# Token loads, weight splits and the later variances of the first layer norm moved inside the first layer's attention

### What is the reference?

```python
x, ln_g, ln_b, w_qkv, w_out = ...          # x: (1, 4096, 256)
mu = mean(x, -1); var = mean((x - mu) ** 2, -1)
xn = (x - mu) * rsqrt(var + 1e-5) * ln_g + ln_b
qk, v = split(xn @ w_qkv.T, 2)             # 8 heads of 64; qk serves as queries and as keys
# windows of 128 tokens; each attends to itself and to its two neighbours
q, k = rotate_and_scale(qk)                # position factors for query and key
attn = softmax(mask(q @ k.T))
x = layernorm(x + (attn @ v) @ w_out.T)
# then: dense FFN, ALiBi attention of 16 heads, FP4-quantised gated FFN, each with a layer norm
```

### What does the change do?

The first block is gone from the usual path (a smaller one, for tokens alone, is left for the fallback that a flag selects). The attention block now issues the loads: four tiles, the wrapped tile, four tiles, the two halves of `w_qkv`, the first position factors, the masks, the other tiles, `w_out`. VectorE measures nine places (tiles 0 to 7 and the wrapped tile 33) and inverts their roots as before, with ScalarE's Sqrt. The other 25 places are measured in steps 0, 1 and 2, at the end of each step's work on VectorE, and their roots are found by VectorE alone: a guess from a bit shift and three Newton steps. The query and key half of the low weights is computed on VectorE, the value half and `w_out` on GpSimd, and the copy and split of `w_out` take place in steps 0 and 1. The small loads of the identity and of the gain and shift move to GpSimd's queue. The whole weights are kept in the room of the next stage's weights.

```diff
+def invert_root_alone(dve, d, inv_dev):
+    step, var, guess, err = (d[n] for n in ('step', 'var', 'guess', 'err'))
+    dve.wait_ge(step, 1)
+    dve.tensor_scalar(guess[:, :].bitcast(I32), var[:, :].bitcast(I32), 1, None, ALU.arith_shift_right).then_inc(step, 1)
+    dve.wait_ge(step, 2)
+    dve.tensor_scalar(guess[:, :].bitcast(I32), guess[:, :].bitcast(I32), -1.0, ROOT_GUESS, ALU.mult, ALU.add).then_inc(step, 1)
+    for n in range(ROOT_STEPS):                                     # ROOT_STEPS = 3
+        found = inv_dev if n == ROOT_STEPS-1 else guess[:, :]
+        dve.wait_ge(step, 4*n+3)
+        dve.tensor_tensor(err[:, :], guess[:, :], guess[:, :], ALU.mult).then_inc(step, 1)
+        dve.wait_ge(step, 4*n+4)
+        dve.tensor_tensor(err[:, :], err[:, :], var[:, :], ALU.mult).then_inc(step, 1)
+        dve.wait_ge(step, 4*n+5)
+        dve.tensor_scalar(err[:, :], err[:, :], -0.5, 1.5, ALU.mult, ALU.add).then_inc(step, 1)
+        dve.wait_ge(step, 4*n+6)
+        dve.tensor_tensor(found, err[:, :], guess[:, :], ALU.mult).then_inc(step, 1)
+    dve.wait_ge(step, 4*ROOT_STEPS+3)
...
         @block.sync
-            sp.dma_start(ident[:, :], D['ident']).then_inc(ident_loaded, 16)
-            sp.dma_start(gain[:, :], D['gain']).then_inc(scales_loaded, 16)
-            sp.dma_start(shift[:, :], D['shift']).then_inc(scales_loaded, 16)
+            load_tiles(0)
+            sp.dma_start(X[:, TILES+1, :], x[:, TILES-1, :]).then_inc(before_loaded, 16)
+            load_tiles(1)
+            sp.dma_start(whole_qkv[:, :, 0:INNER], w_qkv[:, :, 0:INNER]).then_inc(qk_weights_loaded, 16)
+            sp.dma_start(whole_qkv[:, :, INNER:], w_qkv[:, :, INNER:]).then_inc(v_weights_loaded, 16)
+            for n in range(TURN_SLOTS): load_turns(n)
             sp.dma_start(seen[:, :, :, :], D['seen']).then_inc(masks_loaded, 16)
+            for n in range(2, TILES//4): load_tiles(n)
+            sp.dma_start(X[:, TILES, :], x[:, 0, :]).then_inc(after_loaded, 16)
+            sp.dma_start(whole_out, D['w_out0_strips'].rearrange("(k p) n -> p k n", p=P)).then_inc(out_weights_loaded, 16)
...
         @block.gpsimd
+            pool.dma_start(ident[:, :], D['ident']).then_inc(ident_loaded, 16)
...
+            pool.wait_ge(weights_high, 2)
+            pool.tensor_tensor(w_low[:, :, INNER:], whole_qkv[:, :, INNER:], w_high[:, :, INNER:].bitcast(F32),
+                    ALU.subtract).then_inc(v_weights_low, 1)
             for i in STEPS:
+                if i == 0: pool.wait_ge(masks_loaded, 16)
+                if i == 1:
+                    pool.wait_ge(weights_high, 3)
+                    pool.tensor_tensor(out_low[:, :, :], whole_out, out_high[:, :, :].bitcast(F32),
+                            ALU.subtract).then_inc(out_weights_low, 1)
...
         @block.scalar
-            take_root(act, deviation)
+            take_root(act, first)
+            for loaded, columns in ((qk_weights_loaded, slice(0, INNER)), (v_weights_loaded, slice(INNER, 2*INNER))):
+                act.wait_ge(loaded, 16)
+                act.copy(w_high[:, :, columns], whole_qkv[:, :, columns]).then_inc(weights_high, 1)
...
+                if i == 0:
+                    act.wait_ge(out_weights_loaded, 16)
+                    act.copy(out_high[:, :, :], whole_out).then_inc(weights_high, 1)
...
         @block.vector
-            aggregate(dve, deviation, sums, moments, aggregated_before=AGGREGATED_EARLY)
-            invert_root(dve, deviation, inv_dev)
+            FIRST = list(range(FIRST_PLACES))+[TILES+1]             # FIRST_PLACES = 8
+            REST = [range(8, 16), range(16, 24), range(24, TILES+1)]
+            for t in FIRST: measure(t)
+            dve.wait_ge(tiles_measured, len(FIRST))
+            for t in FIRST: ins = dve.bn_aggr(moments[:, t, :], sums[:, t, :])
...
+            invert_root(dve, first, ((0, FIRST_PLACES, inv_dev[:, 0:FIRST_PLACES]),
+                    (FIRST_PLACES, FIRST_PLACES+1, inv_dev[:, TILES+1:RING])))
+            def measure_rest(part):
+                for t in REST[part]: measure(t)
+                dve.wait_ge(tiles_measured, len(FIRST)+sum(map(len, REST[:part+1])))
+                for t in REST[part]: ins = dve.bn_aggr(moments[:, t, :], sums[:, t, :])
+                if part+1 < len(REST): return
...
+                invert_root_alone(dve, rest, inv_dev[:, FIRST_PLACES:TILES+1])
+            def split_weights():
+                dve.wait_ge(weights_high, 1)
+                dve.tensor_tensor(w_low[:, :, 0:INNER], whole_qkv[:, :, 0:INNER], w_high[:, :, 0:INNER].bitcast(F32),
+                        ALU.subtract).then_inc(qk_weights_low, 1)
...
                 if is_window(i-2): invert_totals(i-2)
+                if i == 1-NORMALISED_AHEAD: split_weights()         # NORMALISED_AHEAD = 5
+                if 0 <= i < len(REST): measure_rest(i)
```

More of the change, by code:

```diff
@@ L23 @@
 LN_EPS = 1e-5
+ROOT_GUESS = float(0x5F3759DF)
+ROOT_STEPS = 3
 L0_HEADS = 8
@@ L44 @@
 AGGREGATED_EARLY = TILES//2
+FIRST_PLACES = 8
 HEADS = 16
@@ L192, in aggregate, with invert_root @@
     dve.tensor_scalar(d['var'][:, :], moments[:, 0:tiles, 1], LN_EPS, None, ALU.add).then_inc(step, 1)
-def invert_root(dve, d, inv_dev):
-    tiles, step, var, guess, err = (d[n] for n in ('tiles', 'step', 'var', 'guess', 'err'))
+def invert_root(dve, d, parts):
+    step, var, guess, err = (d[n] for n in ('step', 'var', 'guess', 'err'))
     dve.wait_ge(d['rooted'], 1)
@@ L207, in invert_root, with load_tokens @@
     dve.wait_ge(step, 5)
-    dve.tensor_tensor(inv_dev[:, 0:tiles], err[:, :], guess[:, :], ALU.mult).then_inc(step, 1)
+    for begin, end, inv_dev in parts:
+        ins = dve.tensor_tensor(inv_dev, err[:, begin:end], guess[:, begin:end], ALU.mult)
+    ins.then_inc(step, 1)
     dve.wait_ge(step, 6)
-def load_tokens_and_weights(nc, D, X, sums, moments, names, highs, lows):
+def invert_root_alone(dve, d, inv_dev):
+    step, var, guess, err = (d[n] for n in ('step', 'var', 'guess', 'err'))
+    dve.wait_ge(step, 1)
[13 more added lines that the diff above has]
+    dve.wait_ge(step, 4*ROOT_STEPS+3)
+def load_tokens(nc, D, X, sums, moments):
     with ExitStack() as ctx:
         def sem(name): return ctx.enter_context(nc.semaphore(name))
-        whole = [ctx.enter_context(nc.sbuf_tensor(f"{name}_whole", list(high.shape), F32, allow_name_mangling=True)) for name, high in zip(names, highs)]
         loaded = [sem(f"lm_loaded{n}") for n in range(8)]
@@ L220, in load_tokens_and_weights @@
         measured = sem("lm_measured")
-        weight_loaded = [sem(f"{name}_loaded") for name in names]
-        high_ready = sem("w_high_ready")
-        low_ready = sem("w_low_ready")
         block = ctx.enter_context(nc.Block())
@@ L230, in _ @@
                 sp.dma_start(X[:, 4*n:4*n+4, :], x[:, 4*n:4*n+4, :]).then_inc(loaded[n], 16)
[L231 to L234, removed]
             sp.dma_start(X[:, TILES, :], x[:, 0, :]).then_inc(wrapped, 16)
             sp.dma_start(X[:, TILES+1, :], x[:, TILES-1, :]).then_inc(wrapped, 16)
[L239 to L243, removed]
         @block.vector
@@ L256, in _ @@
             for t in range(AGGREGATED_EARLY, RING): measure(t)
[L258 to L265, removed]
 def slot_of(n):
@@ L275, in place_of, with windowed_attention @@
     return (n-1) % RING
-def windowed_attention(nc, D, X, sums, moments, moments_after, inv_dev, totals, w_high, w_low, out_high, out_low, load_next):
+def windowed_attention(nc, D, X, sums, moments, moments_after, inv_dev, totals, w_high, w_low, out_high, out_low, weights, load_next):
     with ExitStack() as ctx:
@@ L365, in windowed_attention @@
         aggregated = sem("l_aggregated")
-        deviation = deviation_buffers(nc, ctx, 'd0', RING)
+        whole_qkv = weights[:, 0]
+        whole_out = weights[:, 1, 0, :].rearrange("p (k n) -> p k n", n=DIM)
+        tiles_loaded = [sem(f"l_tiles_loaded{n}") for n in range(TILES//4)]
+        before_loaded = sem("l_before_loaded")
+        after_loaded = sem("l_after_loaded")
+        qk_weights_loaded = sem("l_qk_weights_loaded")
+        v_weights_loaded = sem("l_v_weights_loaded")
+        out_weights_loaded = sem("l_out_weights_loaded")
+        weights_high = sem("l_weights_high")
+        qk_weights_low = sem("l_qk_weights_low")
+        v_weights_low = sem("l_v_weights_low")
+        out_weights_low = sem("l_out_weights_low")
+        tiles_measured = sem("l_tiles_measured")
+        first = deviation_buffers(nc, ctx, 'd0', FIRST_PLACES+1)
+        rest = deviation_buffers(nc, ctx, 'd0_rest', RING-1-FIRST_PLACES)
         STEPS = range(-6, RING+2)
+        NORMALISED_AHEAD = 5
         is_position = lambda n: 0 <= n < RING
@@ L378, in _, with load_tiles, load_turns @@
         def _(sp):
-            sp.dma_start(ident[:, :], D['ident']).then_inc(ident_loaded, 16)
-            sp.dma_start(gain[:, :], D['gain']).then_inc(scales_loaded, 16)
-            sp.dma_start(shift[:, :], D['shift']).then_inc(scales_loaded, 16)
```

(63 more changed lines are left out.)

### What did one profiled run look like?

How to read it: one execution, slowest core, us unless ns; L and a number is a source line. 1 busy time by engine, 2 the same in 40 slices (tenths; PEclk the granted TensorE clock), 3 DMA queues, 4 the chain that set the end, 5 groups by cost and what they waited for, 6 DMA issues and landing times. The chain is left out here.

```text
span 1054.6 us, 21680 instructions; the slowest of 8 cores (1049.7 to 1054.6 us)
## 1 busy us (share of the span) xinstructions
PE 925.4 (88%) x8683; PEld 693.4 (66%) x8683; DVE 612.5 (58%) x1268; ACT 601.2 (57%) x806; POOL 434.7 (41%) x494
## 2 busy tenths in 40 slices
PE   0567999999999999983899999969989999998593
PEld 0356888888888888872799999967842322334362
DVE  4755777777777777535556555359930071222584
ACT  1256666666666666523754444325479899896221
POOL 2446666666666666522201000014413278700141
PEclk9978999999999999986899999979999999999797
DMA  8200000000000030001000000004839755200000
GB/s 228 56 15 11 12 12 12 12 17 12 12 12 12 12 93 8 2 2 36 1 2 1 1 1 1 1 1 147 200 98 171 130 93 95 52 7 16 0 1 23
DMA packets 40060, 42.69 MB, mean 40 GB/s; under 512 B 10452, under 2 KB 33896, under 8 KB 39840
## 3 DMA queue, kind: packets, MB, share of 16 engines
q1 hardware_dynamic: 31088, 34.53, 13.5%
q0 software_dynamic: 8864, 6.70, 3.5%
HBM read 33.55 MB, written 7.60 MB: 39 GB/s over the span
## 5 line engine op out<-in xcount | busy, mean ns | idle before, releaser
L566 ACT ACTIVATE f_probs<-pf_scores 128x768 f32<-128x768 f32 (+2 forms) x136 | 105.3, 775 | 146.3 <-PE pf_scores L498 144.6
L2336 ACT ACTIVATE probs<-scores 128x1536 f32<-128x1536 f32 x126 | 175.5, 1444 | 17.1 <-PE scores L2280 9.3
L411 POOL TENSOR_TENSOR f_probs<-f_probs,seen 128x512 f32<-128x512 f32 x128 | 147.1, 1170 | 40.0 <-ACT f_probs L566 40.0
L498 PE MATMUL pf_scores<-queries_high,f_key_parts 128*128 128x384 f32 (+2 forms) x272 | 94.5, 349 | 17.4 <-DVE queries_low L660 10.7
L2302 PE MATMUL out_strips<-probs,V_all 128*32 128x512 f32 (+2 forms) x792 | 101.7, 582 | 0.0
L498 PE MATMUL pf_scores<-queries_low,f_key_parts 128*128 128x384 f32 (+2 forms) x272 | 91.2, 337 | 0.0
L521 PE MATMUL pf_out<-f_probs,f_values 128*32 128x128 f32 x3072 | 89.7, 273 | 0.0
L631 DVE TENSOR_TENSOR f_products<-pf_qk,f_turns 128x512 f32<-128x512 f32 x132 | 81.9, 682 | 13.1 <-PE pf_qk L451 13.1
L521 PEld LDWEIGHTS pf_out<-f_probs,f_values 128*32 128x32 f32 x3072 | 85.1, 110 | 5.7 <-issue 0.2
L1213 ACT ACTIVATE hidden<-p_h,b 128x512 f32<-128x512 f32 x64 | 44.1, 690 | 76.5 <-PE p_h L1166 75.0
L1242 DVE TENSOR_TENSOR h_low<-hidden,h_high 128x512 fp32r<-128x512 f32 x64 | 56.8, 890 | 46.6 <-ACT h_high L1216 45.8
(11 more groups left out here) (248 smaller groups left out, 2391.6 us busy)
## 6 DMA issues: line engine op xcount, KB each, us to landing
k_parts<-parts SPq DMA_DIRECT2D x16, 384.0 KB, 4.3
key_rows<-k_parts SPq DMA_DIRECT2D x48, 128.0 KB, 6.3
f_turns<-in_turned SPq DMA_DIRECT2D x34, 128.0 KB, 2.1
X<-in_x SPq DMA_DIRECT2D x8, 512.0 KB, 12.3
ffn_weights<-in_w SPq DMA_DIRECT2D x2, 1024.0 KB, 10.5
query_rows<-q_parts SPq DMA_DIRECT2D x24, 64.0 KB
w_qkv_whole<-in_w_qkv SPq DMA_DIRECT2D x1, 1024.0 KB, 15.1
key_rows<-in_kpos SPq DMA_DIRECT2D x8, 128.0 KB, 3.7
```

The source lines that it names most:

```text
L411: pool.tensor_tensor(met, met, seen[:, side, table:table+1, :].to_broadcast([P, 4, P]), ALU.mult).then_inc(masked, 1)
L498: mm = pe.matmul(p_scores[:, head, q], keys[:, n%3, pair, head, :], queries[:, pair, head].rearrange("p s q -> p (s q)")[:, q], start=m == ...
L566: act.activation(probs[:, n%4, 2*pair:2*pair+2, slots[0]:slots[-1]+1, :].rearrange("p h s q -> p h (s q)"), p_scores[:, :, slots[0]*P:(slo ...
L2336: act.activation(probs[:, n%4, 0:(end-first)*BANK], scores[:, n%2, 0:end-first, :].rearrange("p a b -> p (a b)"), ACT.Exp).then_inc(exps_d ...
```

### How fast was the old version?

| what | before |
|---|---|
| measured time, median of 3 | 1057.94 us |
| profiled execution, its own time | 1056.55 us |
| span of its slowest core, mean granted TensorE clock | 1054.6 us, 0.957 |
| last instruction of the first block's queues that the trace shows (token measuring, DVE) | 24.92 + 3.38 us |
| first projection matmul of the second block | 36.87 us |
| first scoring matmul | 56.97 us |
| busy from 50 to 60 us: PE, DVE, ACT, POOL | 4.80, 5.34, 5.38, 3.62 us of 10 |
| busy from 90 to 120 us: PE, DVE, ACT, POOL | 26.28, 19.50, 18.27, 19.22 us of 30 |
| busy from 200 to 300 us: PE, DVE, ACT, POOL | 100.00, 77.17, 65.63, 66.96 us of 100 |

### What was predicted before the run?

The start was taken as a serial chain, with TensorE full after about 120 us, so the start's saving stays: 18 gained less 7 lost, 1057.9 - 11 = 1047 us; forecast 1046.5, 1041 to 1052 in 8 cases of 10.

### Faster or slower?

Change in run time: -1.1%.

The changed kernel takes 1045.72 us (median of 17 runs) against 1057.81 us for the kernel before (17 runs). The ratio is 0.9891, with a 95% interval of 0.9877 to 0.9904, so about 12 us are gained. Some executions are slow ones, in which the cores of one die show a lower granted clock; the ratios leave them out (two of these 17, at 1061.76 and 1123.33 us, and in the experiments four of the 13 of the kernel before and one of the four without measuring). The profiled execution took 1045.7 us, and its slowest core spans 1044.0 us (before: 1056.55 and 1054.6).

What follows compares the result with a forecast made beforehand.

Steps and rivals of the forecast that it cites:

- The gain: At the kernel's start: the first projection comes near 19 us instead of 36.87, about 18 us earlier.
- the variance addition: At the start, between aggregation and root of the first nine places: 1.14 us, as in the kernel before.
- The terms that the forecast names: At the start: measuring ends near 10.0 us, aggregation 0.7, variance 1.14, root and small operations 1.6; first tile normalised 13.6 to 14.2.
- The last term: From first normalised tile to first projection: the old 3.95 us plus 1 to 2 us for VectorE's query and key weight split.
- The loss: In steps 0 to 2: added measuring on VectorE longer than its wait for the projection (2.34 to 2.65 us), near 7 us.
- the three parts: Added VectorE work sticking out of the projection wait: about 1 us each in steps 0 and 1, 5 us in step 2.
- The third part: Step 2: nine places, the variance and 14 small operations take about 8 us on VectorE, of which 5 stick out.
- Output weights: Their copy and split should fit in idle time of ScalarE and GpSimd, with no loss.
- The other side: Weights and position factors land late, pipeline fills at the old time, VectorE work comes on top: about 1064 us; slower 0.02.

### Why was the prediction right in direction and size, and where its terms were off?

**Cause.** The forecast was 1046.5 us, and 1045.72 us were measured. The kernel got faster because place 0 no longer waits until all 34 places are measured and rooted. The median start of the first projection moved from 35.84 to 20.10 us, 15.7 us earlier, and VectorE's first split of queries (`queries_low`, which comes once a step) 16.5 us earlier. About 6 us of that were paid back in steps 0 to 2, as VectorE now does the other 25 measurements there, so that 10.5 us were left; the measured times are 12.1 us apart. With everything in the new block but all 34 places measured first, the kernel took 1059.24 us, no gain at all, and its first projection came at 39.04 us. So dropping the first block was not the cause; with it the way from the last measuring to place 0 became only about 1.5 us shorter (core 0).

**The gain, forecast as 18 us, measured as about 16.** The forecast set 19 us against 36.87 us, which was the start on core 0 alone; the median over the cores was 35.84, and that is 1.0 us of the difference. On core 0 itself the start came 17.1 us earlier. The new start came at 20.10 us (median), 1.1 us late. Measuring was to end at 10.0 us and ended at 12.0 (median), since the second load of four tiles came late: at 10.37 us on core 1. Against that, the variance addition was carried over at its 1.14 us. In the kernel before, GpSimd cleared a buffer from 28.62 for 2.66 us, to 31.28, and the addition ran from 30.18 to 31.32. It was stretched by GpSimd. With all 34 places in one lot and GpSimd idle the same 128x34 operation took 0.18 us, and the two operations of the changed kernel 0.17 and 0.14. That step alone was 0.9 us too long. So place 0 was normalised at 14.37 us (median), just behind the forecast of 13.6 to 14.2, with two errors in opposite directions. The terms that the forecast names give 13.4 us here rather than 13.6 to 14.2, and 18.4 to 19.4 for the projection.

The last term was the way from the first normalised tile to the first projection. I took 3.95 us plus 1 to 2 us for VectorE's weight split, and left out that GpSimd splits the value half ahead of the low part of place 0. The way took 6.0 us (median), 6.42 us on core 1 (14.51 to 20.93) and 5.10 on core 0 (14.71 to 19.81). On cores 1 and 2 GpSimd's split took 3.31 and 2.97 us instead of 2.34, as VectorE's split was running when it began, and `x_low` stood behind it. On core 0 GpSimd was first, for 2.34 us, and now VectorE was held up, as this timeline of core 0 of the changed kernel shows:

```profile
15.51 2.34 POOL L451 TENSOR_TENSOR w_qkv_low<-ffn_weights,w_qkv_high 128x1024 fp32r<-128x1024 f32 x1 [9.73 <-ACT w_qkv_high L604]
...
16.62 1.38 DVE L701 TENSOR_SCALAR f_xn<-X,moments,inv_dev 128x256 f32<-128x256 f32 x1
17.92 1.74 DVE L695 TENSOR_TENSOR w_qkv_low<-ffn_weights,w_qkv_high 128x1024 fp32r<-128x1024 f32 x1
```

The normalisation of place 1 ended at 18.00 us, just behind the end of GpSimd's instruction at 17.85, and VectorE's split ended at 19.66, just ahead of the projection at 19.81. With GpSimd's split moved behind place 0 the way took 4.12 us on every core, the first projection came at 18.3 us (median) and the kernel took 1043.16 us.

**The loss, forecast as 7 us, measured as about 6.** The forecast let the measuring fill VectorE's wait, so that only what is longer than the wait counts. In kind this held. Without the 25 measurements and roots the kernel took 1040.0 us, 5.7 us less, and the stretch from the first to the fifth query split was 48.1 us, as in the kernel before (48.0), against 53.3 with them. The sizes did not hold. The forecast was 1, 1 and 5 us for the three parts. On core 0 the step times rose by 0.43 us (11.27 to 11.70), 1.29 us (12.48 to 13.77) and 3.18 us (12.57 to 15.75), 4.9 us in all. The third part was worked out as about 8 us of VectorE time; it was 7.05, since the variance addition was again over-priced. The forecast also counted only the wait for the projection as room (2.34 to 2.65 us by its rows; in step 1 it was 2.98). VectorE has later waits in the same step, and they shrank by 1.2 us (from 0.57 and 3.00 us to nothing and 2.36). With the variance addition and the Newton steps left out, step 2 took 12.44 us on core 0, no more than before the change, and the kernel took 3.2 us less. So measuring and aggregating nine places was free in step 2, and the 3.24 us of small operations behind them were the whole of its loss.

The forecast had no term for TensorE's clock, and here luck came in. From the first to the sixth query split the kernel before took 60.4 us (median). The changed kernel took 65.4 to 65.7 us on cores 0, 4, 5 and 6, and 67.0 to 67.6 us on the other four, where the granted clock was low as the work resumed behind step 2 (0.72 and 0.60 on core 1 from 85 to 95 us, 1.00 on core 0). So VectorE's added work cost about 5 us where the forecast had 7, and the cores with the lower clock lost another 1.3 to 2.2 us. The two errors nearly cancel on them.

**Output weights.** Their copy took 1.05 us on ScalarE and their split 2.38 us on GpSimd. They were forecast to fit in idle time, and they did: with them in place and the measuring gone, the stretch was 48.1 us against 48.0 before.

**The other side.** A late landing of weights and position factors, with a full loss on top, was the strongest way to end slower. It did not happen. ScalarE copied the query and key half at 13.25 us on core 1 directly after its root, and waited 1.43 us for the value half, which it began to copy at 15.71. On no core was either half later than that. The first products on core 1 waited for the projection and not for the position factors.

**What the sum leaves.** At the sixth query split the cores are 10.5 us ahead (median). The span of the slowest core, as the median over the runs, went from 1054.3 us (nine runs of the kernel before) to 1043.8 us (15 runs of the changed one), 10.5 us less again. So the whole gain inside the cores' spans arises at the start, as forecast, and it is close to the forecast of 11. The measured time is longer than that span in each of these runs: by 4.1 us before (median, 2.0 to 4.9) and by 2.1 us after (1.6 to 2.6). That is where the rest of the 12.1 us comes from. In the kernel with all places in one lot it was 1.9 us, and without the Newton steps 3.4. No run shows its cause, and the forecast had nothing for it.

### What carries over to other kernels?

When a pipeline starts behind a whole-input reduction, feed it from the few places that its first steps need, and put the rest where the profile shows an engine waiting: about 10.6 us of measuring and aggregating, put beside waits of 2.3 to 3 us a step, lengthened the three steps of core 0 by only 1.6 us together when nothing else was added. Small operations that run behind them when the room is used up are lost one for one (3.24 us of them cost their step 3.3). Count all the waits of a step as room, and not only the first. Order the loads for that first lot only, as the same order with the whole input needed first gave the gain back (1059.24 us). A duration taken from one place in a trace may hold another engine's interference, so look at what the neighbour did in the same microseconds before it is used as a price.

### What did the runs show of the hardware that was not expected?

**VectorE and GpSimd hold each other up.** The same VectorE addition over 128x34 took 1.14 us while GpSimd cleared a buffer and 0.18 us with GpSimd idle. The same GpSimd subtraction over 128x1024 took 2.34 us on core 0 and 3.31 us on core 1, where VectorE's split, from 16.74 to 17.96 us, was already running when GpSimd's began at 16.84. The two overlap by 1.12 us, and 0.97 us are lost. On core 2 they overlap by 0.78 us, and 0.63 us are lost. So the one that came second lost nearly the whole overlap. The Trainium skill, "SBUF — State Buffer", section "Who interferes with whom", says that of a VectorE operation in a two-port mode and a GpSimd one the first to issue gets the shared ports for the whole instruction and the other "fully blocks". The traces agree: on core 0, where GpSimd's subtraction was first, the normalisation of place 1 took 1.38 us instead of 0.40 and ended 0.15 us behind GpSimd's instruction; on core 3 it began 0.05 us behind GpSimd's instruction, took 2.44 us and again ended 0.15 us behind it.

**The same extra VectorE work cost some cores 2.2 us more.** Step 2 and the one after it took 15.75 + 12.33 us on core 0, and 16.56 + 13.78 us on core 1. Cores 2, 3 and 7 went like core 1, and cores 4, 5 and 6 like core 0. These are stretches of 5 us of core 0, then of core 1. They show busy times and, after PE, PEld (TensorE's weight loads), DVE, ACT and POOL, the granted TensorE clock as the third number from the end:

```profile
75.00:80.00 5.00, 2.86 (x8) 2.60 (x9) 4.43 (x12) 2.50 (x4) 2.00 (x2) 0.62 0.00 0
80.00:85.00 5.00, 4.70 (x18) 3.69 (x16) 4.44 (x28) 0.23 (x1) 0.00 (x0) 0.70 0.01 3
85.00:90.00 5.00, 2.66 (x20) 2.06 (x24) 3.82 (x7) 3.90 (x7) 4.69 (x6) 1.00 0.09 26
90.00:95.00 5.00, 5.00 (x128) 4.33 (x121) 3.59 (x9) 2.53 (x6) 3.29 (x4) 1.00 0.01 2
```

```profile
75.00:80.00 5.00, 2.07 (x11) 1.84 (x11) 3.64 (x9) 3.33 (x6) 2.90 (x3) 1.00 0.00 0
80.00:85.00 5.00, 2.83 (x16) 2.14 (x14) 4.41 (x28) 0.00 (x0) 0.00 (x0) 1.00 0.01 3
85.00:90.00 5.00, 2.15 (x7) 1.65 (x8) 4.64 (x9) 3.46 (x6) 3.88 (x5) 0.72 0.09 26
90.00:95.00 5.00, 5.00 (x67) 3.24 (x69) 2.01 (x5) 3.21 (x5) 4.04 (x5) 0.60 0.01 2
```

Core 0 was at its low clock (the 1.2 GHz level) for a part of the time from 75 to 85 us, with means of 0.62 and 0.70, and was back at 2.4 GHz when the work resumed. Core 1 kept the high clock through these 10 us, in which TensorE was busy for 4.90 us, and then dropped, to means of 0.72 and 0.60 from 85 to 95 us. A 128x384 scoring matmul took 0.34 us on core 0 at 88.60 and 0.52 us on core 1 at 89.62. Without the measuring both steps took 12.3 to 12.6 us on all eight cores, so this loss too comes with the added work. Why the cores differ in this was not tried.
